# New job orders for the five engines of a fused adaLN attention and feed-forward kernel

### What is the reference?

```python
# x (16, 1024, 256), float32; 16 heads of 16 channels; silu(c) @ wmod gives six vectors per batch element
sa, ca, ga, sb, cb, gb = mod[:, 0], ..., mod[:, 5]
ga = (2 * (ga >= 0) - 1) * jnp.maximum(jnp.abs(ga), 0.25)    # gb alike
h = layernorm(x) * (1 + ca) + sa
# causal attention
scores = jnp.einsum('bhqd,bhkd->bhqk', Q, K) / jnp.sqrt(dk)   # Q, K, V = heads of h @ W.T
scores = jnp.where(causal, scores, NEG)
e = jnp.exp(scores - jnp.max(scores, axis=-1, keepdims=True))
out = (e / e.sum(-1, keepdims=True)) @ V                      # heads joined
x = x + ga * (out @ WO.T)
h = layernorm(x) * (1 + cb) + sb
x = x + gb * ffn(h)    # per group of 2048 tokens: (h @ W1.T + b1) @ W2.T + b2, no nonlinearity between
```

### What does the change do?

The five strings are replaced by others. Each holds the same jobs the same number of times, apart from the choice between M and N; the code that walks them is the same. In the last jobs of TensorE K moves behind everything, the last c jobs come ahead of all four w pieces, and T is placed among the f pieces. At VectorE's end `SRSCC` becomes `SRCSC` (S: statistics of half of the last tokens, R: the read of the next bank, C: their normalisation); at its start `BlFl` becomes `BBllF` (B: a weight split, l: a low part of a projection, F: a normalisation).

```diff
@@ -95,34 +95,34 @@
 EXP_END = [sum(len(exp_slots(i)) for i in range(n + 1)) for n in range(STEPS)]
 
 PE_ORDER = """
-GvMMvaaNvMMMNvNrmMEEMEEENqqEMNqqEENVrMEEqqEMMGMEvvMEENVEENVrENEEVNEvNEvqqNENEVEEEMVEEMaEMVVrEMEE
-NEPMNPENEMEVNEEPMEENPNVENEEVEENVraMENVVENEEEMEVEEMVEENqqNEEVEEMENqqNEEVENMEEVEEMEMEVEEENNavvNEEV
-rMaqMEqNEVNEEEMVENVEENvvMEEVMEEMvvNEqqEEMNqqEEMVEEMEVrEMMEEVEEEMVMEENqqEMEVEMEEwEEwEEVVMEEwEEwME
-EqqMEEMVENEEVrNENEEVNEEqqEMEMVrEEMVENEEMEVEENEVENEEbEENEVENEMEVEENVrENEEVNEEENVENEEMEVNEEEVEMEcE
-MVrVENEENvvEMEVEEMEEMEVEEMrVENEEVNEEEMVEENEVEEMEVEMEVEMcNEEVENEEMEEVrENEEVVNEEEffEMEEVMEEEMVEMEM
-EEVEVNEEMEVNEEEVNENEEVrNEEEffEEENEMEVEEENVEMEENVEMEEVENEENVEEwwEENEVNEEEwwEENVEEMEVrMEENEVEMEEVE
-ENEVEMEVVEENEMVEENEVEEEMNEEVENEEVEENEwEEEwccrVVEEEfwEEwEEEfEEVVEEfEEfEEVEEEzEEVEEVEEEzEEEVVVEEzV
-VczKwwcwwffffTKKKTffffK
+GvNNvavMMaNNvMMrmMEENEENqqMEqqEEMMqqEENVrMEENGEMEMvvMEEVEMEVrVNEEMqqMEvvNEEMEVEMEEVEENarMEVEMEVE
+MEPNMPEMENEVEEMPNNPENEVENEEVMEVrEMaEMEVEEMENEVEEMVVNEEqqMEEVNEENEVENEqqNEENVEENaENvvNEENVEEEMVrE
+EMaENqqMEENVNEEVVEEMEMvvMEEVNEEMvvNEqqNEEMqqEENVEENEVEENNrVEEEMVEMEEMqqMEEVENEEwEEwEEVVNEEwEEwEE
+NqqNEENVrEENEVNEEMEVNEEqqMEEVEMMEEVrEEMEVEMEEbENEVEEMEENEVEMEMVMEEVrEMEENVEENEVEEMNEEVEMEEVEENcE
+MVVENEENvvENEVrENEEEMEVEENVEENENrVMEEEVENEEMEVEEVEMEMEVcNEEVEMNEEEVrEMEEVVMEEEffENEEVENEEMEVENEE
+MEEVVNEMEEVEMEVEMEEMVrMEEEfEEfEMEVEMEMEEVEENEEMEVEMEEMEVVMEEEwwEENEVNEEwEEwENEVrMEEVENEENVNEEEVE
+NEEVEMEVVNEEENVEENENEVEEMEVEENEMVEEEwccwEErVEEEfEEVEEwEEwEEfEEVVEEfEEfEEVEEVEEEVEEzEEzEEEVVVEEVz
+VczcwwwwfffTfTffffKKKKK
 """
 ACT_ORDER = """
-XdXXHdXXXdHXXXXXXhXXXXXXXhXXXXXXXXXXXXhXXoXXXXXXXXXXXXXXXXoXhHXXXXXXXXXXXXXXXoXXHXXXXXXXoXXXXXXX
-XhXXXhXXXXXXXXXXXXXHXXXHXXXXXXXXXohXXXXXXXXXXXXXXXXXXXXhXXhXXXXXXXXXXXXXXXoXXhXXXXXXXXXXXXXXXXXX
-hXXXXXXXXXXXXXXXoXXXXXXXXXXXXXXXXXXXXXXXXXXoXhXXXXXXXXXXXXXXoXXXXXXXXXXXoXXXXXXXXXXXXXoXXXXXXXXX
-XXXXXoXXXXXXXXXXXXXXXXXXXXXXXXXXXXXXoXXXXXXXXXXXXXXXXXXXXXXXXXoXXXXXXXXXXXXXXXXXXXXXXXXXXXXXXXXX
-XXoXXXXXXXXXXXXXXXXXzXXzXXXX
+XdXXHdXXHXdXXXXXhXXXXhXXXXXXhXXXXXXXXXXXoXXXXXXXXXXXXXXXXoXHXXXXhXXXXXXXXXXXoXXXXXXXHXXXoXXXXXXX
+XXhXXXXXXXXHXXXXXXXXXXhXXXXHXXXXXoXXXXXhXXXXXhXXXXXXXXXXXXXhXXXXXXXXXXXXXXXXoXXXXXXXXXXXXhXXhXXX
+XXXXXXXXXXXXXXXXoXXXXXXXXXhXXXXXXXXXXXXXXXXXoXXXXXXXXXXXXXXXoXXXXXXXXXXXXoXXXXXXXXXXXoXXXXXXXXXX
+XXXXXoXXXXXXXXXXXXXXXXXXXXXXXXXXXXXXXXoXXXXXXXXXXXXXXXXXXXXXXXoXXXXXXXXXXXXXXXXXXXXXXXXXXXXXXXXX
+XXXXoXXXXXXXXXXXXXXXzXXzXXXX
 """
 DVE_ORDER = """
-BlFlRRRRRRRgRxBxRxxRRRXRRRRgRRRxRRRRRRgRxRRRRRRxRRxRRRXRiRRnRRgRRRRRRgRtRRRiRRRRtRinRRRRRRRRRRin
-RRRgRRRRtRRRRRRRtntRtRtytRRiRRRyRRRyRRRRRRRRyRRYRRRRRRRRRRiRiRRRRRRRRRRRRnRRRRiRiRRRRRRRRRnRRiRR
-RRRRRRRRRiRiRnyRyRRyRRRRRRRyRYRiRRRnRRyyRRyyYiRRRRRSRSCCRRRR
+BBllFRRxRRxRRRxRgRRRRRgRRRxRRXRRRRgRRRxRRxRRRRRxRRxRRRgRRRnRiRRRRRRgRRXRRRRRnRiRRRRiiRRRRRRRRRRn
+RgRRRtRtRRRRRRttRtRtyiytnRtRRyRRRRyRRRYRRRRRRRRRRRRRRiRRRRRiRRRRRRRRRRRinRRRRRRRRRRRRRRRRnRRiiRR
+RRRRRRRiRRRyyiRnRRRyRyRRRRRRRRYRRRniRiyRyRyyRYRRRRRSRCSRCRRR
 """
 POOL_ORDER = """
-ZLZnZLknlIklknkkkNnZlkkZglkgkZkLknkkZIkLkZlNkknLkglLknlkldkdkkllnknkklkgnJOnkkkkgkknkAkklkkkkknk
-kkkkknkdkdkknkkkkgdgJdOnkkAkkgJOkkkgkdgAeeYY
+ZLnLlknklknkZIlNkgnkkkLZkkZlkkknkkZkLZZINLknkkllkLglgglndkkdkknlZklknknkJOnkkklknkgkkklkkAkkkdkn
+kkkkkknkkkdknkgkdkgkdJOnkkkAkJgOdkkkggkAeeYY
 """
 SP_ORDER = """
-dxddnWxWsnsqlUnoWsRnpsWoluRnpoiqWUpiopisnqjsolijspujjuunslsoqinsnpqlujRosRpnoniupuioujnsponliqjo
-jpiouuniupjpojiinjpOjunopijiujuOO
+xdddxnsnsWWlWqnsnoopRUnsWloqipopRjiupniissulojWuqujssjpnosqnUlinsplquRojpnonuiuiupjsnouijjnpsqoo
+ploniupjuuiRpjiiojnjouppiinOujjOO
 """
```

### What does the profiler show before the change?

One profiled execution on the slowest core, in us unless ns is written; L12 is line 12 of the kernel. 1 busy time (PEld: TensorE's weight loads), 2 busy tenths in 40 slices (PEclk: granted clock), 3 DMA queues, 4 the chain that ended last, 5 costly groups with the idle time before them and its releaser, 6 DMA issues.

```text
span 285.6 us, 6452 instructions; the slowest of 8 cores (283.5 to 285.6 us)
## 1 busy us (share of the span) xinstructions
PE 276.7 (97%) x2117; PEld 123.1 (43%) x2118; DVE 244.8 (86%) x752; ACT 201.5 (71%) x419; POOL 127.6 (45%) x209
## 2 busy tenths in 40 slices
PE   7899999999999999999999999999999999999995
PEld 2647534445543244334333352342325233554674
DVE  5859999999999999998999999989898997056692
ACT  2214266786389978698889899988788798698221
POOL 5104427397290572154243748431340347617741
PEclk9899999999999999999999999999999999999999
DMA  6916264665722136434325812535111030103104
GB/s 136 303 71 184 66 203 142 163 206 160 178 74 71 39 88 168 115 115 131 96 57 113 260 49 51 170 75 155 41 41 57 5 128 0 41 21 95 37 3 147
DMA packets 29461, 30.41 MB, mean 106 GB/s; under 512 B 7028, under 2 KB 24436, under 8 KB 29428
## 3 DMA queue, kind: packets, MB, share of 16 engines
q1 hardware_dynamic: 28468, 29.26, 35.9%
q10 hardware_dynamic: 960, 0.74, 0.9%
HBM read 17.55 MB, written 10.60 MB: 99 GB/s over the span
## 4 chain that ended last, share of the span: by engine, by line
PE 80%; DVE 9%; ACT 4%; DMA 3%; issue 2%; ACTq 1%; SPq 0%; DVEq 0%
PE ps_out L710 23%; PE ps_exp L679 16%; PE ps_max L660 11%; PE ps_max L766 10%; PE ps_exp L757 6%; DVE scratch L1167 4%; PE ps_exp L786 3%; ACT probs L1000 3%; PE ps_exp L902 3%; DMA hT_c<-in_wmod 3%; PE ps_exp L721 2%; PE ps_max L799 1%; PE ps_max L825 1%; PE ps_max L710 1%; DVE stage L1187 1%
## 5 line engine op out<-in xcount | busy, mean ns | idle before, releaser
L1000 ACT ACTIVATE probs<-ps_exp 128x512 f32<-128x512 f32 (+2 forms) x320 | 156.7, 561 | 22.7 <-PE ps_exp L679 21.1
L1167 DVE CUSTOM_DVE_ANT_0 scratch<-ps_max,causal 128x128 bf16<-128x128 f32 (+3 forms) x256 | 109.6, 484 | 2.5 <-PE ps_max L660 1.9
L1174 DVE TENSOR_REDUCE mx_low<-ps_max 128x2 f32<-128x1024 f32 x64 | 76.4, 1217 | 3.4 <-PE ps_max L660 2.3
L710 PE MATMUL ps_out<-probs,v_ones 128*32 128x512 f32 (+3 forms) x768 | 77.5, 484 | 0.2 <-ACT o_raw L1014 0.2
L679 PE MATMUL ps_exp<-q_stack,k_stack 64*128 64x512 f16 (+3 forms) x384 | 76.4, 328 | 0.9 <-ACT probs L1000 0.3
L660 PE MATMUL ps_max<-k_stack,q_stack 62*128 62x512 f16 (+3 forms) x384 | 66.1, 328 | 1.2 <-DVE mx L1167 0.9
L1418 POOL TENSOR_SCALAR_AFFINE_SELECT probs<-probs 128x512 f32<-128x512 f32 x64 | 40.3, 636 | 49.4 <-ACT probs L1000 49.2
L679 PEld LDWEIGHTS ps_exp<-q_stack,k_stack 64*128 64x128 f16 x384 | 24.9, 94 | 59.3 <-ACT probs L1000 45.0
L660 PEld LDWEIGHTS ps_max<-k_stack,q_stack 62*128 62x128 f16 x384 | 19.0, 94 | 31.4 <-issue 13.8
L710 PEld LDWEIGHTS ps_out<-probs,v_ones 128*32 128x32 f32 x768 | 16.7, 108 | 24.3 <-issue 17.5
L1441 POOL TENSOR_TENSOR rstd<-rstd,exponent 128x4 f32<-128x4 f32 (+1 forms) x9 | 9.0, 1005 | 30.0 <-DVE rstd L1210 30.0
(11 more groups left out here) (123 smaller groups left out, 303.3 us busy)
## 6 DMA issues: line engine op xcount, KB each, us to landing
qk_parts<-stage SPq DMA_DIRECT2D x36, 128.0 KB, 2.4
outputs<-o_raw SPq DMA_DIRECT2D x14, 256.0 KB, 2.2
xa<-in_x SPq DMA_DIRECT2D x6, 512.0 KB, 6.8
q_stack<-qk_parts SPq DMA_DIRECT2D x12, 192.0 KB, 3.6
k_stack<-qk_parts SPq DMA_DIRECT2D x12, 192.0 KB, 3.6
w<-in_w SPq DMA_DIRECT2D x2, 1024.0 KB, 7.1
o_num<-outputs SPq DMA_DIRECT2D x14, 128.0 KB
o_rden<-reciprocals SPq DMA_DIRECT2D x14, 128.0 KB
```

The costliest lines, as they stand in the source:

```text
L710: last = nc.tensor.matmul(bank[32 * h:32 * h + 32, first:end], v_ones[:, b, j, at:at + 32], probs[:, n % RING, h, first - HALF + width:end ...
L1000: nc.scalar.activation(probs[:, n % RING, at:4:2, 0:width] if heads > 1 else probs[:, n % RING, at, 0:width], act_bank("E", i)[:, 0:heads ...
L1167: ins = nc.vector.tensor_tensor_reduce(scratch[:, first // 2, x, at:at + width], ps_max[:, first + x, at:at + width], causal[:, HALF - wid ...
L1174: nc.vector.tensor_reduce(mx_low[:, p % 2, :, evens[0], t], ps_max[:, first:first + 2, 0:width], AX_X, ALU.max).then_inc(dve_read, 1)
```

### How long did it take before?

| | us |
|---|---|
| times, two runs | 290.79, 306.62 (median 298.71) |
| profiled execution | 287.33 |
| its span, slowest core | 285.6 |
| all cores | 283.5 to 285.6 |
| PE busy (share) | 276.7 (97%) |
| DVE busy | 244.8 (86%) |
| ACT busy | 201.5 (71%) |
| POOL busy | 127.6 (45%) |

### What happened to the run time?

New time over old: 1.0741, so slower.

The changed kernel takes 309.19 us (median; 307.17 to 336.05 over 13 runs) against 289.47 us for the kernel before (286.13 to 307.12 over 10): a ratio of 1.0741, 95% interval 1.0689 to 1.0792. The profiled cores span 300.4 to 306.2 us, against 283.5 to 285.6 us before.

A forecast was written before the change was run, and what follows sets the result against it. The prediction took VectorE, with 10.27 us idle from 40 to 240 us, as the bound. Middle 1 to 2 us either way, start under 1 us and tail about zero left 289 us, as before; range 282 to 298.

The forecast's parts named there:

- the least room: Between 40 and 240 us: VectorE, busy 189.73 of 200 us, limits most, leaving at most 10.27 us to win; ScalarE next.
- The step that failed: Long middle, 40 to 240 us: same alternation of maxima, exponentials and values, so VectorE's idle time moves 1 to 2 us either way.
- The sum: Whole kernel: middle, start and tail together give 289 us, with no change of sign that could be argued.
- The tail: Kernel's end: last transposes about 0.7 us later, a moved transpose and modulation give back 0.4 to 0.6 us; about zero.
- At the start: Kernel's start: second weight split moves ahead of two low parts, VectorE does the same work; under 1 us.
- The slower case: Middle: VectorE and ScalarE wait for each other, 10 us more, about 299 us; chance of over 2% slower 0.16.

### Why was the prediction wrong?

The prediction gave 289 us, with a range of 282 to 298 us and no change as the likeliest outcome; the changed kernel took 309.2 us. The measured cause: the change made the kernel 7.4% slower through SyncE's new order, the one that decides when transfers are issued. With the new orders of the four compute engines kept whole, moving 3 weight loads in SyncE's string took the kernel from 309.2 to 297.4 us (ratio to the kernel before 1.0741 to 1.0323). Moving the last stores and loads of keys and queries, and the steps of the softmax sums, took it to 291.2 us (1.0110, interval 0.9990 to 1.0230), with VectorE busy for 189.9 us from 40 to 240 us where it was 189.7 us before the change and 171.5 us after it. The converse holds for the first part: the old kernel with those weight loads at the new place, and the load of keys ahead of that of queries as there, took 299.5 us, 1.0401 times its time. SyncE's order has to fit those of the other engines, however, and is not good or bad by itself: with the weights early and SyncE's old order in the second half, the new compute orders took 296.5 us, and VectorE waited 10.1 us for sums that came later than it now reads them.

**What bounds the kernel.** The prediction said that VectorE, busy 189.7 of 200 us in the middle, has the least room. That held, and it is why the loss was so direct: VectorE lost 11.0 us from 40 to 80 us and 8.2 us from 200 to 240 us; from 40 to 240 us it lost 18.2 us in all, of the 20.6 us that the span grew. An engine with 5% of slack cannot make up a stall.

**The step that failed.** The prediction said that the new order "keeps the same alternation of maxima, exponentials and values", and that it would therefore move VectorE's idle time "by 1 to 2 us either way". The idle time of those 200 us went from 10.3 to 28.5 us. The alternation of the compute jobs was not what failed: the waits of TensorE's weight loads for ScalarE were 43.3 us where they had been 45.0 us, those for VectorE's maxima 9.8 us where they had been 6.7 us. What the step left out was SyncE's string. The sum has no term for it, although the diff shows `WWlWq` (W a weight load, l the load of keys, q that of queries), so two weight loads of 1 MB go out 4.4 and 0.6 us ahead of the queries; in the kernel before, one had gone out 14.8 us ahead of them and the other behind them.

**First stall.** With wo, w1 and w2 issued from 48 to 53 us, around and ahead of the queries of the next passes, these queries landed in 9.88 us; TensorE stood for 9.7 us. Put ahead of the weights they landed in 4.82 us, but TensorE then stood for 7.2 us before the scores that need the row maxima, whose two transfers of 4 KB were now behind the weights. The profile names nothing that ended this wait; that it was the maxima is read from the order of the transfers. With two of the weight loads 14 us earlier and the third behind all of these small transfers the stall was gone. This agrees with the Trainium skill, "DMA: Bandwidth & Descriptors", section "Queues, rings and completion order": it says that the transfers issued by SyncE share one row of rings, and that each DMA engine takes the descriptors of a ring in order.

**Second stall.** SyncE waits in order as well. The last load of keys stood behind the load of another pass's sums, which waited for a store that took 3.9 us to land (SyncE issued nothing for 3.0 us of it); the keys then took 3.6 us and TensorE waited 4.0 us. A store of reciprocals that VectorE's next sums depend on stood behind a wait for a division by GpSimd and took 6.8 us to land (with the weights already moved, VectorE waited 2.6 us for those sums). Moved one at a time, the waits passed to a neighbour: with only the last keys and queries early, TensorE stood for 3.7 us before the scores that need the maxima in place of 4.0 us for the keys, and VectorE was busy for 27.7 us from 200 to 240 us as before that edit. With this and the first queries ahead of the weights, both stalls were still there, 7.7 and 3.2 us long, and the kernel took 303.5 us.

**The clock.** Each long stall also cost speed behind it. In the changed kernel TensorE's granted clock was 1.00 until the stall, fell within it (0.64 in the mean from 60 to 66 us), and was 0.50 (the 1.2 GHz level) from 66 to 72 us when it worked again, and 1.00 (2.4 GHz) from 72 us on:

```profile
60.00:66.00 6.00, 0.00 (x0) 0.00 (x0) 0.00 (x0) 0.00 (x0) 0.00 (x0) 0.64 0.86 222
66.00:72.00 6.00, 5.93 (x36) 1.65 (x38) 3.62 (x11) 2.83 (x6) 1.27 (x2) 0.50 0.02 5
72.00:75.00 3.00, 3.00 (x33) 1.45 (x34) 2.35 (x3) 2.52 (x6) 0.00 (x0) 1.00 0.00 0
```

In the 6 us at half clock VectorE was busy for 3.62 us only, starved by TensorE, against 5.74 us in the same window of the kernel before. So 2.1 of the 11.0 us came after the transfer had landed. Not all of it is the clock's: 0.8 us passed until VectorE had its first scores, at 66.81 us. Behind the second stall, of 4.0 us, the clock was 0.50 too, from 216 to 221 us.

**The tail.** The hand sum for the end was about right: the last transposes were forecast about 0.7 us late for want of the second half's statistics, with 0.4 to 0.6 us given back by moving a transpose and its modulation, a figure for which no row was given. Measured from the end of TensorE's last values product, these transposes began after 11.3 us in place of 10.6 (298.67 - 287.35 and 277.83 - 267.19), and the kernel ended after 18.9 us in place of 18.4 (306.2 - 287.35 and 285.6 - 267.19). So the delay was 0.7 us as forecast and about 0.2 us came back, not 0.4 to 0.6. At the start, forecast at under 1 us, VectorE had done 31.2 to 33.5 us of work by 40 us on the eight cores, in place of 31.5 to 33.7: no difference.

**The slower case.** "VectorE and ScalarE wait for each other as much again", 10 us more, had the right kind of damage, VectorE's idle time, but the wrong partner: it was SyncE's transfers. At 10 us it priced about half of the 18.2 us, and its 299 us lay 10 us under the measured time.

What stays open: whether the compute engines' new orders cost anything by themselves. The best of these kernels is at 1.0110 with an interval from 0.9990 to 1.0230, so up to 2.3% is possible and nothing is too. In its trace VectorE is as busy from 40 to 240 us as before the change (189.9 and 189.7 us), so little of it can lie there. For the second stall there is no converse: no run gives the old kernel SyncE's new second half, or SyncE's whole new string.

### What carries over to other kernels?

Read the order of the transfers first when a schedule changes, before that of the compute engines: for each load that the next stage needs, look at what stands ahead of it in the same queue, both in bytes and in waits. Put large loads where no small transfer is needed for as long as they take, and put loads ahead of waits that they do not depend on. When a mended stall only moves to the next transfer, the cure was not wrong but incomplete: go on until the idle time of the bound engine in that stretch is back to its old value.

### What did the runs show of the hardware?

- Two transfers of 4 KB can hold up the kernel nearly as long as large ones: with the row maxima's two transfers behind 2 MB of weights TensorE stood for 7.2 us, with two of 192 KB there for 9.7 us. The DMA engines were busy for 0.84 of the time from 54 to 66 us in the first of these kernels and for 0.96 from 56 to 60 us in the second.
- Issuing can get slower too when much is outstanding: the two issues of the maxima took SyncE 5.06 us right behind the weights and 1.15 us where two of the weights had long gone out and the third had not. In the changed kernel it was the two issues of the queries, right behind the weights, that were slow (4.11 us, and 0.79 us ahead of the weights); those of the maxima after them took 1.16 us.
- After a stall of 9.7 us, and again after one of 4.0 us, TensorE came back at 0.50 of its clock, and a pair of its 512-column products took 0.61 us in place of 0.39. The Trainium skill, "TensorE: Matmul & The Clock Gate", section "What's actually happening", names the same two levels, 1.2 and 2.4 GHz, with the lower as the idle state; the trace agrees (0.50, then 1.00).
